# Expert gates read back from DRAM in place of a gate matmul, in a two-layer sequence kernel on Trainium2

### What does this kernel compute?

```python
h = relu(einsum('td,ndf->ntf', flat, shared_w1) + shared_b1[:, None, :])
out = flat + einsum('ntf,nfd->td', h, shared_w2) + shared_b2.sum(0)
scores = sigmoid(flat @ centroids.T) + bias
vals, idx = top_k(scores, 4)
gating = zeros_like(scores).at[arange(T)[:, None], idx].set(vals)
gating = gating / clip(gating.sum(-1, keepdims=True), 1e-08)
for w1, b1, w2, b2, g in experts:          # all 16, every token
    rout += (relu(flat @ w1 + b1) @ w2 + b2) * g[:, None]
return out + rout
```

### Which lines change?

The router no longer cuts the gates into bf16 parts. TensorE turns the fp32 `g` in four banks, ScalarE copies each bank to SBUF and issues a DMA that stores it to a DRAM tensor `gates` of 18 x 2,048, and it waits for all four stores before its list ends. In the experts stage SyncE reads, for each token block and tile, the gates of that tile's rows back into one of five SBUF buffers, a broadcast read for each expert that has rows in the tile (42 reads for 25 tiles; 256 KB per tile). A read into a buffer waits for the gated product that last used it. VectorE multiplies SBUF by SBUF after a wait for the reads. The gate matmul, its wait, the constant matrix and its load are gone, and the hidden product has three PSUM banks. The diff, cut:

```diff
+def gate_segments(f):
+    rows, r = [], f * P
+    while r < (f + 1) * P:
+        if r < EXPERTS * FF:
+            e, end = r // FF, min((r // FF + 1) * FF, (f + 1) * P)
+            rows.append((r - f * P, end - f * P, e, 1))
...
 router_phase, tensor:
-                pe.wait_ge(parts_ready, PARTS)
+                pe.wait_ge(g_ready, 2)
                 for t in range(TILES):
-                    last = nc.tensor.transpose(ps_part[t // 8][0:PARTS * EXPERTS, t % 8 * P:(t % 8 + 1) * P],
-                                               parts[:, t, :, :].rearrange("p a e -> p (a e)"), M.ident16[:, :])
-                    if t % 8 == 7:
+                    last = nc.tensor.transpose(ps_turned[t // 4][0:EXPERTS, t % 4 * P:(t % 4 + 1) * P], g[:, t, :],
+                                               M.ident[:, :])
+                    if t % 4 == 3:
                         last.then_inc(turned, 1)
 router_phase, scalar:
-                for n in range(2):
+                for n in range(NBLK):
+                    b = slice(n * BLK, (n + 1) * BLK)
                     act.wait_ge(turned, n + 1)
-                    nc.scalar.activation(gate_parts[:, n * 1024:(n + 1) * 1024],
-                                         ps_part[n][0:PARTS * EXPERTS, :], ACT.Copy)
+                    nc.scalar.activation(gT[:, b], ps_turned[n][0:EXPERTS, :], ACT.Copy).then_inc(copied, 1)
+                    act.wait_ge(copied, n + 1)
+                    nc.scalar.dma_start(gates[:, b], gT[:, b]).then_inc(stored, 16)
+                act.wait_ge(stored, NBLK * 16)
 router_phase, vector:
-                for n in range(PARTS):
-                    nc.vector.tensor_copy(parts[:, :, n, :], whole[:, :, :]).then_inc(parts_ready, 1)
...
 experts_phase:
-        gate_parts = s.sb("gate_parts", [PARTS * EXPERTS, TOKENS], BF16)
+        gates = nc.dram_tensor("mo_gates", (EXPERTS, TOKENS), FP32).ap()
...
-        rows = s.sb("rows", [PARTS * EXPERTS, FTILES * P], BF16)
+        NG = 5
+        gate = [s.sb(f"gate{n}", [P, BLK]) for n in range(NG)]
...
-        ps_h = [s.ps(f"h{n}") for n in range(2)]
-        ps_g = [s.ps(f"g{n}") for n in range(2)]
+        NP = 3
+        ps_h = [s.ps(f"h{n}") for n in range(NP)]
...
             def _(sp):
                 sp.dma_start(b1[:, :], D["b1"]).then_inc(small_loaded, 16)
-                sp.dma_start(rows[:, :], D["expert_rows"].bitcast(BF16)).then_inc(small_loaded, 16)
+                with sp.Fori(0, NBLK) as i:
+                    for f in range(FTILES):
+                        wait_apart(sp, gated_ready, done(i, f - NG), M.passed)
+                        for p0, p1, e, n in gate_segments(f):
+                            of = gates[e:e + n, ds(i * BLK, BLK)]
+                            of = of if n > 1 else of.rearrange("o t -> (o t)").partition_broadcast(p1 - p0)
+                            sp.dma_start(gate[f % NG][p0:p1, :], of).then_inc(gate_loaded[f % NG], 16)
...
-                pe.wait_ge(small_loaded, 32)
+                pe.wait_ge(small_loaded, 16)
...
-                            pe.wait_ge(relu_ready, done(i, f - 2))
+                            pe.wait_ge(relu_ready, done(i, f - NP))
...
                             last.then_inc(h_product, 1)
-                            wait_apart(pe, gated_ready, done(i, f - 2), M.passed)
-                            nc.tensor.matmul(ps_g[f % 2][:, :], rows[:, fs], gate_parts[:, ds(i * BLK, BLK)],
-                                             start=True, stop=True).then_inc(g_product, 1)
...
                         dve.wait_ge(relu_ready, done(i, f))
-                        dve.wait_ge(g_product, done(i, f) - FTILES)
+                        dve.wait_ge(gate_loaded[f % NG], loads(i, f))
                         dve.wait_ge(low_ready, done(i, f - 2))
-                        nc.vector.tensor_tensor(gated[f % 2][:, :], hidden[f % 2][:, :], ps_g[f % 2][:, :],
+                        nc.vector.tensor_tensor(gated[f % 2][:, :], hidden[f % 2][:, :], gate[f % NG][:, :],
                                                 ALU.mult).then_inc(gated_ready, 1)
```

More of the change, by code:

```diff
@@ L739, with router_phase @@
 CUT_EARLY = 4
[L742 to L752, removed]
+def gate_segments(f):
[4 more added lines that the diff above has]
+            rows.append((r - f * P, end - f * P, e, 1))
+        elif r < EXPERTS * (FF + 1):
+            end = EXPERTS * (FF + 1)
+            rows.append((r - f * P, end - f * P, 0, EXPERTS))
+        else:
+            end = (f + 1) * P
+            rows.append((r - f * P, end - f * P, 0, 1))
+        r = end
+    return rows
+def router_phase(nc, M, gates, D, load_weights, cut_weights):
     with scope(nc, "ro") as s:
@@ L761, in router_phase @@
         g = s.sb("g", [P, TILES, EXPERTS])
-        parts = s.sb("parts", [P, TILES, PARTS, EXPERTS], BF16)
-        rest = [s.sb(f"rest{n}", [P, TILES, EXPERTS]) for n in range(PARTS - 1)]
+        gT = s.sb("gT", [EXPERTS, TOKENS])
         ps_score = s.ps("score")
-        ps_part = [s.ps(f"part{n}", (P, 1024), BF16) for n in range(2)]
+        ps_turned = [s.ps(f"turned{n}") for n in range(NBLK)]
         loaded, product, squashed, step = s.sem("loaded"), s.sem("product"), s.sem("squashed"), s.sem("step")
-        g_ready, parts_ready, turned = s.sem("g_ready"), s.sem("parts_ready"), s.sem("turned")
+        g_ready, turned, copied, stored = s.sem("g_ready"), s.sem("turned"), s.sem("copied"), s.sem("stored")
         with nc.Block() as block:
@@ L832, in _ @@
                                         ALU.mult).then_inc(g_ready, 1)
-                dve.wait_ge(g_ready, 1)
-                whole = g
-                for n in range(PARTS):
-                    nc.vector.tensor_copy(parts[:, :, n, :], whole[:, :, :]).then_inc(parts_ready, 1)
[L837 to L842, removed]
 def experts_phase(nc, M, D):
     with scope(nc, "mo") as s:
-        gate_parts = s.sb("gate_parts", [PARTS * EXPERTS, TOKENS], BF16)
+        gates = nc.dram_tensor("mo_gates", (EXPERTS, TOKENS), FP32).ap()
         w1, w1L = s.sb_both("w1", [P, KD, FTILES * P])
@@ L883, in cut_weights @@
                                         ).then_inc(w_low, 1)
-        router_phase(nc, M, D, gate_parts, load_weights, lambda pool: cut_weights(pool, range(CUT_EARLY)))
+        router_phase(nc, M, gates, D, load_weights, lambda pool: cut_weights(pool, range(CUT_EARLY)))
         xH = s.sb("xH", [P, KD, TOKENS], FP32R)
@@ L900, in experts_phase @@
         high_ready, low_ready = s.sem("high_ready"), s.sem("low_ready")
-        h_product, g_product, relu_ready = s.sem("h_product"), s.sem("g_product"), s.sem("relu_ready")
+        h_product, relu_ready = s.sem("h_product"), s.sem("relu_ready")
+        gate_loaded = [s.sem(f"gate_loaded{n}") for n in range(NG)]
         gated_ready, used = s.sem("gated_ready"), s.sem("used")
@@ L907, in done, with loads @@
             return i * FTILES + (FTILES + f + 1)
+        def loads(i, f):
+            each = [16 * len(gate_segments(n)) for n in range(f % NG, FTILES, NG)]
+            return i * sum(each) + sum(each[:f // NG + 1])
         with nc.Block() as block:
@@ L924, in _ @@
                             pe.wait_ge(w_low, 2 * f + 2)
-                            pe.wait_ge(relu_ready, done(i, f - 2))
+                            pe.wait_ge(relu_ready, done(i, f - NP))
                             for c in range(KD):
                                 xs = (slice(None), c, ds(i * BLK, BLK))
-                                nc.tensor.matmul(ps_h[f % 2][:, :], w1H[:, c, fs], xH[xs], start=(c == 0), stop=False)
-                                nc.tensor.matmul(ps_h[f % 2][:, :], w1H[:, c, fs], xL[xs], start=False, stop=False)
-                                last = nc.tensor.matmul(ps_h[f % 2][:, :], w1L[:, c, fs], xH[xs],
+                                nc.tensor.matmul(ps_h[f % NP][:, :], w1H[:, c, fs], xH[xs], start=(c == 0), stop=False)
+                                nc.tensor.matmul(ps_h[f % NP][:, :], w1H[:, c, fs], xL[xs], start=False, stop=False)
+                                last = nc.tensor.matmul(ps_h[f % NP][:, :], w1L[:, c, fs], xH[xs],
                                                         start=False, stop=(c == KD - 1))
                             last.then_inc(h_product, 1)
-                            wait_apart(pe, gated_ready, done(i, f - 2), M.passed)
-                            nc.tensor.matmul(ps_g[f % 2][:, :], rows[:, fs], gate_parts[:, ds(i * BLK, BLK)],
-                                             start=True, stop=True).then_inc(g_product, 1)
                         if f == 1:
```

7 lines of the change are left out of this document (3 added, 4 removed).

### What did one profiled run look like?

The page is one execution under the profiler, slowest core; times in us unless marked ns, Lnnn a source line. Parts: engine busy times, 40 slices in busy tenths (PEclk is TensorE's granted clock), DMA queues, the critical chain, the costliest instruction groups (busy, mean ns, idle before and its releaser), DMA issues. The chain is left out here.

```text
span 2299.3 us, 42247 instructions
## 1 busy us (share of the span) xinstructions
PE 2020.7 (88%) x15772; PEld 1607.0 (70%) x15772; DVE 1464.3 (64%) x3372; ACT 811.5 (35%) x1364; POOL 478.1 (21%) x457
## 2 busy tenths in 40 slices
PE   7899999999988869999985566659599999999996
PEld 6688888888876656666651122237489999999996
DVE  0055555555556544444446899964799999898974
ACT  4422322223233323333335444433333333424230
POOL 2223333333343046000001666621000000000000
PEclk9999999999999959999997788879899999999998
DMA  1100000000020030000000000030011111011211
GB/s 59 34 12 18 14 21 21 10 21 10 21 67 17 0 121 1 0 0 0 0 1 20 0 0 1 0 95 23 37 75 39 75 39 75 38 75 39 75 39 37
DMA packets 32207, 70.78 MB, mean 31 GB/s; under 512 B 8265, under 2 KB 25545, under 8 KB 29375
## 3 DMA queue, kind: packets, MB, share of 16 engines
q1 hardware_dynamic: 32095, 69.25, 8.7%
HBM read 66.88 MB, written 2.36 MB: 30 GB/s over the span
## 5 line engine op out<-in xcount | busy, mean ns | idle before, releaser
L1665 PEld LDWEIGHTS re_ps_wheel<-re_sb_spread,re_sb_of_b 128*128 128x128 bf16 x3072 | 216.3, 155 | 7.4 <-issue 2.1
L1665 PE MATMUL re_ps_wheel<-re_sb_spread,re_sb_of_b 128*128 128x32 bf16 x3072 | 217.1, 255 | 0.6 <-DVE re_sb_spread L1846 0.6
L1732 ACT ACTIVATE re_sb_z<-re_ps_misc 128x512 bf16<-128x512 f32 x192 | 105.7, 593 | 243.0 <-PE re_ps_misc L1612 188.2
L1655 PE MATMUL re_ps_wheel<-re_sb_z,re_sb_is_b 128*128 128x32 bf16 x3072 | 178.5, 235 | 10.0 <-DVE re_sb_is_b L1808 9.8
L1005 DVE TENSOR_TENSOR mo_sb_gated<-mo_sb_hidden,mo_ps_g 128x512 f32<-128x512 f32 x100 | 68.8, 688 | 181.6 <-ACT mo_sb_hidden L975 181.6
L1655 PEld LDWEIGHTS re_ps_wheel<-re_sb_z,re_sb_is_b 128*128 128x128 bf16 x3072 | 176.7, 115 | 10.7 <-issue 10.7
L1289 POOL TENSOR_TENSOR sc_sb_bx<-sc_sb_dtx,sc_sb_bs 128x1024 f32<-128x1024 f32 x64 | 150.6, 2354 | 84.6 <-DVE sc_sb_h L1301 70.3
L1301 DVE TENSOR_TENSOR_SCAN sc_sb_h<-sc_ps_a,sc_sb_bx 128x512 f32<-128x512 f32 x128 | 150.3, 1206 | 21.3 <-ACT sc_ps_a L1279 21.3
L491 POOL TENSOR_TENSOR g_sb_squares_sum<-g_sb_squares_sum,at_sb_qT 128x512 f32<-128x512 f32 x64 | 81.8, 1278 | 345.6 <-ACT at_sb_qT L396 345.6
L413 DVE COPY at_sb_v<-at_ps_v 128x256 f32<-128x256 f32 x128 | 53.6, 418 | 156.9 <-PE at_ps_v L296 156.9
L975 ACT ACTIVATE mo_sb_hidden<-mo_ps_h,mo_sb_b 128x512 f32<-128x512 f32 x100 | 68.7, 687 | 203.7 <-PE mo_ps_h L930 203.7
(11 more groups left out here) (255 smaller groups left out, 4908.9 us busy)
## 6 DMA issues: line engine op xcount, KB each, us to landing
re_sb_b_all<-re_b SPq DMA_DIRECT2D x16, 2048.0 KB, 8.1
at_sb_w<-in_qkv_w_dram SPq DMA_DIRECT2D x17, 384.0 KB, 3.1
mo_sb_w<-in_w_dram SPq DMA_DIRECT2D x10, 640.0 KB, 9.0
at_sb_tbl<-in_decay_dram SPq DMA_DIRECT2D x17, 193.5 KB, 2.9
all_sb_xT<-in_xT_dram SPq DMA_DIRECT2D x1, 2048.0 KB, 7.9
gt_sb_w<-in_gate_w_dram SPq DMA_DIRECT2D x16, 128.0 KB, 2.0
pr_sb_wo<-in_out_w_dram SPq DMA_DIRECT2D x4, 512.0 KB, 5.6
all_sb_x<-in_x_dram SPq DMA_DIRECT2D x1, 2048.0 KB, 12.5
```

The lines of the kernel that those rows point to most:

```text
L1655: last = nc.tensor.matmul(wheels[:, q, :, t].rearrange("p (a r) -> p a r", a=2), is_b[:, token, :], z[:, n, :, :].rearrange("p r (a t) -> ...
L1665: last = nc.tensor.matmul(wheels[:, q, :, t], of_b[T % 2][q // 2][:, :, (q % 2) * QT + t], spread[:, q, n, :, t], start=(n == 0), stop=(n ...
L1732: nc.scalar.activation(z[:, n, 4 * j:4 * j + 4, :].rearrange("p a t -> p (a t)"), misc[j % 2][:, :], ACT.Copy).then_inc(S["z_ready"], 1)
```

### How long did it take before?

| what | value |
|---|---|
| median of three executions | 2301.3 us |
| the profiled execution: own time / span | 2301.09 us / 2299.3 us |
| router stage (from the load of the centroids to the next stage's first DMA) | 817.4 to 844.5 us |
| experts stage, first matmul to the last of block 3 | 849.4 to 1190 us |
| busy in the whole span: PE, DVE, ACT, POOL | 88%, 64%, 35%, 21% |
| mean granted TensorE clock | 0.945 |

### What was expected?

TensorE's matmul list was taken as the bound; gains of 35.7 (blocks 1 to 3), 9.1 (block 0) and 2.0 (start), less 1.8 (router), made 45.0 us: 2256 us from 2301.09, full range 2250 to 2275, likely case 2250 to 2263.

### What happened to the run time?

Run time went down by 1.8%.

The kernel after took 2260.2 us (median; 2258.6 to 2260.8), the kernel before 2300.9 us in the same comparison: 0.982 of it, 95% interval 0.9803 to 0.9837, **faster by 40.8 us**. That is 1.8%, under 2% but clear of no change. The forecast was 2256 us, with a likely case of 2250 to 2263. The profiled executions took 2301.09 us before and 2259.77 us after.

A forecast was written before the change was run, and what follows sets the result against it.

The forecast's parts named there:

- The step, 3.30 to 2.77: TensorE's step per tile: without the gate matmul, three spacings of 0.99 us become two of 0.23, 0.53 less.
- The rival that kept them: TensorE still loses 0.21 us per step where h and acc meet: 18 us less gain, 2274 us, chance 0.14.
- Blocks 1 to 3: Experts stage, later blocks: each gains 11.9 us from 21 steps of 0.53, 0.7 at its start, 0.1 at its end.
- Block 0: First block of the experts stage: 9.1 us from steps and end, 2.0 from its start.
- The start: Opening of the experts stage: without the load of `rows`, TensorE starts 2.0 us sooner, all counted as gain.
- The step was put at 2.87: Block 0: two GpSimd meetings delay low to about T + 3.04 (T: start of h's last matmul), lengthening steps 0.1 us.
- The router: Router's end: transposes, copies and stores of the gates make the stage open 1.8 us later, ends 1.2 and 3.2.
- The reads: Gate reads on SyncE's queue: 168 DMAs, buffers free five tiles ahead, costing nothing.
- The rival that had them set the pace: SyncE's queue works through reads one after another, deciding from 1.96 us per read: 2460 us, chance 0.06.
- The third bank: Extra PSUM bank for h: buys nothing, since relu ends well before h would reuse the bank with two.
- GpSimd falls behind: Block 0: each meeting costs GpSimd low's whole 0.68 us, tiles take 3.95, 10 to 12 us more: 2267, chance 0.07.
- The clock: Rival: TensorE falls to 1.2 GHz for a few us at block starts, some 2 us each: 2264 us, chance 0.04.

The follow-up runs named there:

- e1: The kernel after with one bf16 matmul of 54 rows put back after each hidden product, without a wait: 2300.2 us, 1.000 of before.
- e3: The kernel after with an fp32r matmul of 128 rows where the gate matmul stood: 2275.4 us, 0.9895 of before.
- e2: The kernel after with only TensorE's wait for gated of tile f - 2 put back, no matmul: 2256.9 us, 0.9822 of before.
- e8: The kernel after with two PSUM banks for the hidden product in place of three: 2256.6 us, 0.9812 of before.
- e5: The kernel after with gate reads only for the first five tiles, those buffers reused ever after: 2257.6 us, 0.9817 of before.
- e6: The kernel after with one gate buffer in place of five: 2394.0 us, 1.0409 of before.
- e7: The kernel after with two gate buffers in place of five: 2260.6 us, 0.9832 of before.
- e9: The kernel after with acc three tiles late in place of two, four high and low buffers in place of three: 2246.1 us, 0.9762 of before.
- e4: The kernel after with relu written back into h's PSUM bank, so gated reads one PSUM operand: 2253.2 us, 0.9805 of before.

### Why was the prediction right, and where its sizes were off?

Its sum was 45.0 us, the stage gained 41.2: blocks 1 to 3 gave 1.5 less than forecast, block 0 with its start 2.2 less. Term by term:

- **The step, 3.30 to 2.77.** Right to the hundredth, seam included: e1 and e3 show that the seams went with the matmul, e2 that the wait had no part in them. The rival that kept them (2274 us) falls. What the forecast had for it, one undisturbed crossing between tiles, was the right row to read.
- **Blocks 1 to 3: 11.9 each forecast, 11.39 measured**, 1.5 us in all. The steps gave 11.0 of their 11.1 (11.39 - 0.57 + 0.16); the edges were mis-sized. A block's end was to give 0.1 and took 0.16 (2.66 in place of 2.50), its start gave 0.57 in place of 0.7. The step of the earlier trace rows was not a usual one: there gated starts 0.72 us after relu, and before the change it is 0.88 in some 80 of 100 tiles. The cover ahead of acc's weights is therefore 0.17 us where gated starts 0.88 after relu, not the 0.33 forecast. It still holds, as forecast, but by half as much.
- **Block 0: 11.1 forecast with its start (9.1 and 2.0), 8.9 measured.** By h(3) the start had given 1.18 (its last matmul 13.72 after the opening in place of 14.90), the 21 steps gave 7.87 in place of 9.03, and the end took 0.16 in place of giving 0.1.
  - The start: TensorE's first matmul does come 2.05 sooner, but that is not the block's gain, as the sum took it to be. acc(0) hangs on low(0), and beside GpSimd gated(0), gated(1) and low(0) took 1.22, 0.95 and 1.21 us, where before they took 0.69, 0.69 and 0.85. TensorE's clock played a part that the forecast did not have: from 850.80 to 855.20 it was granted 0.50, the 1.2 GHz level, and ten matmuls started 0.43 us apart and more, where before there were six such. In e2 and e8 there were eight and acc(0) came 10.06 after the opening; block 0 took 80.69 all the same, with 21 steps of 62.2 us.
  - The step was put at 2.87, is 2.92 in the mean, and 3.0 where the round holds. The mechanism is the one described, and two of its numbers were right: a meeting costs GpSimd 0.46 (0.86 for 0.40; 1.18 for 0.74), and two of them make its tile 2.08 + 0.92 = 3.00, forecast 3.06. The failing term is low's: two meetings at 0.3 were to bring it to T + 3.04, and with T = 893.54 it ends at 896.74 = T + 3.20, acc's weights going in at T + 3.25 in place of T + 2.77. That 0.48, shared by two steps as forecast, makes 0.24 per step of the round (3.00 - 2.77 = 0.23), where 0.1 was taken. The 0.3 was an average over tiles that met GpSimd and tiles that did not; low itself goes from 0.68 to 1.22. That the mean came so near 2.87 is partly luck: in the kernel after the round holds for only a third of the block, in e2 and e8 for most of it (2.96).
- **The router: 1.8 forecast**, 1.80 in the profile of after, but there 0.35 of it stands ahead of `g`; in the ten others with this router, 28.51 to 28.64 is 1.4 to 1.5 more than before. The match to the hundredth is luck. A ScalarE issue took 0.59 the first time and 0.28 afterwards, within the bounds of 0 and 0.7.
- **The reads: nothing forecast**, about 1 us of the stage by e5. The rival that had them set the pace (2460 us) needed reads that go one after another at 1.96 us or more each. The kernel after makes 42 reads in a block of 73.93 us, one per 1.76, while a read takes 2.8 in the median from issue to landing: so they overlap. e6 has 3.4 us for a tile's reads with nothing to hide them, and e7 shows that two buffers hide that almost wholly.
- **The third bank: nothing**, and e8 agrees.
- **GpSimd falls behind (2267 us)**: not in the kernel after, where GpSimd's tiles take 3.03 in the mean and its lead over h shrinks only from 9.9 us (tile 5) to 7.7 (tile 24); the forecast had more than 12, less 2.7. The rival's price, low's whole 0.68 per meeting, was too high, because an operation waits only for what is left of the other. The limit itself is real: e9, with TensorE at 2.77, meets it in its last tiles. The Trainium skill's page "SBUF — State Buffer", Who interferes with whom, was weighed against the 0.46 in the forecast as if the two spoke against each other. They do not. Of the rows at 895.01, 895.52 and 896.13, each ends after the one ahead by its own usual time less some 0.14 (896.19 - 895.60 = 0.59 of 0.74; 896.74 - 896.19 = 0.55 of 0.68; 896.99 - 896.74 = 0.25 of 0.40). That fits whole operations that wait for each other, as the page says, and the 0.46 is what was left of the one ahead (0.61, from 896.13 to 896.74) less that 0.14; e4, which takes the second SBUF operand away as the page would have it, gets 691 ns for gated.
- **The clock**: 1.00 through blocks 1 to 3, as forecast, though TensorE stalls at both edges of a block; in the experts stage only block 0's start has the lower level.

### What carries over to other kernels?

Where one engine's list is the bound, price an instruction by what it does to the spacing of its neighbours too: this matmul cost 0.53 us in a stream whose own matmuls cost 0.23, and taking it out was worth the whole change. When an operand moves from PSUM to SBUF on VectorE, look for GpSimd work beside it, and take the cost from a tile in which the two do meet, not from the mean of a block. After the bound gets faster, find the smallest cover that is left: here it was low's ahead of acc, and one tile more between the two gave 12 us of the stage for one more pair of buffers.

### What did the runs show that was not expected?

- A bf16 matmul of 54 rows between fp32r matmuls of 128 makes spacings of 0.33, 0.32 and 0.33 us; an fp32r matmul of 128 rows in the same place, with the same 512 columns, keeps them at 0.23 (e1, e3). Which of the two differences does it was not tried.
- VectorE and GpSimd can fall into step: three operations per round that each wait for the one before, a round of 3.00 us, and TensorE on the same 3.0 us behind them, though none of the engines needs that long alone (GpSimd 2.08, TensorE 2.77).
- TensorE's wait for GpSimd's cut shows as "issue" in e9, not as a wait for GpSimd; the end of GpSimd's row, 0.12 us ahead each time, tells it.
- Code that the edits don't touch differed by 2 us ahead of the stage and by 4 us behind it between profiles. A gain of a few us had to be read from the stage's own length, and was.
